# Where GpSimd forms the rounding remainders of keys and queries: by chunk in the projections, or by batch in attention's spread

### Which function is being tuned?

```python
x = x + jnp.tanh(g_xattn[0]) * _L0_xattn_ref(_layernorm(x), ctx, ctx, Wq, bq, Wk, bk, Wv, bv, Wo, bo)
x = x + jnp.tanh(g_ffn[0]) * _L0_ffn_ref(_layernorm(x), router_w, router_b, expert_up, expert_down)

def _L0_xattn_ref(Q, K, V, Wq, bq, Wk, bk, Wv, bv, Wo, bo):
    q = Q @ Wq.T + bq; k = K @ Wk.T + bk; v = V @ Wv.T + bv      # 16 heads of 8
    atten = jnp.einsum('bqhd,bkhd->bhqk', q, k) / np.sqrt(HID_DIM)
    atten = jnp.where(mask, -1e10, atten)                        # causal
    atten = jax.nn.softmax(atten, axis=3)
    return jnp.einsum('bhqk,bkhv->bqhv', atten, v).reshape(b, s, d) @ Wo.T + bo
```

### Which lines change?

The chunk-wise `split` is gone from the projection stage. `spread` now subtracts for its own batch: keys in place, queries straight into Qx, with the rounded queries copied beside them, and it waits for the keys' subtraction before it spreads them. VectorE does the same for batch 0. The wait for all subtractions before attention's loop becomes a wait for ScalarE's keys and queries.

```diff
@@ spread(b, p, used)
                 if used is not None:
                     pool.wait_ge(s_ps, used)
-                nc.gpsimd.tensor_copy(Qx[:, p, :, 0], QT[:, :, bass.ds(b * P, P)])
+                    pool.sem_inc(pool_went, 1)
+                at = bass.ds(b * P, P)
+                nc.gpsimd.tensor_tensor(KT[:, REST, at].bitcast(F32R), KT[:, REST, at], KT[:, LEAD, at],
+                                        ALU.subtract).then_inc(rest_ok, 1)
+                nc.gpsimd.tensor_tensor(Qx[:, p, REST, 0], QT[:, REST, at], QT[:, LEAD, at], ALU.subtract)
+                nc.gpsimd.tensor_copy(Qx[:, p, LEAD, 0], QT[:, LEAD, at])
+                pool.wait_ge(rest_ok, b + 1)
+                pool.sem_inc(pool_went, 1)
                 nc.gpsimd.tensor_tensor(Kx[:, p], ...)
...
-            def split(c):
-
-                at = bass.ds(c * CW, CW)
-                for t, ok, ready in ((KT, k_ok, c + 1), (QT, q_ok, c + 2)):
-                    pool.wait_ge(ok, ready)
-                    pool.sem_inc(pool_went, 1)
-                    nc.gpsimd.tensor_tensor(t[:, REST, at].bitcast(F32R), t[:, REST, at], t[:, LEAD, at],
-                                            ALU.subtract).then_inc(rest_ok, 1)
...
-            split(0)
-            with pool.Fori(1, NC - 1) as c:
-                split(c)
             pool.wait_ge(q_ps, NC - 1)
...
             spread(1, 1, None)
-            split(NC - 1)
-            pool.wait_ge(rest_ok, 2 * NC)
+            pool.wait_ge(k_ok, NC)
+            pool.wait_ge(q_ok, NC + 1)
...
             dve.wait_ge(q_ok, 2)
-            dve.wait_ge(rest_ok, 2)
             dve.wait_ge(mask_ok, 1)
-            nc.vector.tensor_copy(Qx[:, 0, :, 0], QT[:, :, 0:P])
+            nc.vector.tensor_tensor(KT[:, REST, 0:P].bitcast(F32R), KT[:, REST, 0:P], KT[:, LEAD, 0:P],
+                                    ALU.subtract).then_inc(rest_ok, 1)
+            nc.vector.tensor_tensor(Qx[:, 0, REST, 0], QT[:, REST, 0:P], QT[:, LEAD, 0:P], ALU.subtract)
+            nc.vector.tensor_copy(Qx[:, 0, LEAD, 0], QT[:, LEAD, 0:P])
+            dve.wait_ge(rest_ok, 1)
             nc.vector.tensor_tensor(Kx[:, 0], ...)
```

### What did one profiled run look like?

The page is one execution under the profiler, slowest core; times in us unless marked ns, Lnnn a source line. Parts: engine busy times, 40 slices in busy tenths (PEclk is TensorE's granted clock), DMA queues, the critical chain, the costliest instruction groups (busy, mean ns, idle before and its releaser), DMA issues.

```text
span 476.3 us, 14073 instructions
## 1 busy us (share of the span) xinstructions
PE 417.4 (88%) x4464; PEld 327.3 (69%) x4502; DVE 328.5 (69%) x1128; ACT 308.4 (65%) x890; POOL 259.5 (54%) x314
## 2 busy tenths in 40 slices
PE   2988799999999999999999998648999999999900
PEld 2554466666676666666666666547999999999900
DVE  3898365868788888788887987663655654554563
ACT  2677889889898888898888988362334334334300
POOL 5456842434368286584673844774556555555520
PEclk9999899999999999999999999777999999999975
DMA  4439300000000000000000000123333333232569
GB/s 132 129 90 276 121 1 3 2 2 1 3 20 30 1 31 18 13 30 6 24 24 6 31 14 32 54 86 90 93 106 93 93 100 102 76 92 74 154 178 294
DMA packets 43140, 32.43 MB, mean 68 GB/s; under 512 B 4465, under 2 KB 38770, under 8 KB 43106
## 3 DMA queue, kind: packets, MB, share of 16 engines
q1 hardware_dynamic: 38530, 22.30, 17.1%
q0 software_dynamic: 4576, 9.71, 5.9%
HBM read 18.50 MB, written 13.50 MB: 67 GB/s over the span
## 4 chain that ended last, share of the span: by engine, by line
PE 76%; DVE 8%; issue 4%; ACT 4%; DMA 3%; POOL 1%; SPq 1%; DVEq 0%; POOLq 0%; ACTq 0%
PE bank L1045 14%; PE bank L1172 13%; PE bank L1033 12%; PE bank L1023 12%; PE bank L1163 11%; PE bank L1019 5%; PE bank L1148 2%; ACT probs L536 2%; PE bank L1060 2%; DMA halves<-probs,ids 2%; PE bank L1053 2%; DVE rows_sb L645 1%; DMA KT<-halves 1%; SPq L323 1%; PE bank L1062 1%
## 5 line engine op out<-in xcount | busy, mean ns | idle before, releaser
L536 ACT ACTIVATE probs<-bank,nmax 128x128 f32<-128x128 f32 x512 | 143.8, 396 | 22.8 <-DVE nmax L683 22.8
L683 DVE TENSOR_REDUCE nmax<-bank 128x4 f32<-128x512 f32 x128 | 82.9, 686 | 37.7 <-PE bank L1023 34.8
L480 POOL DMA_INDIRECT halves<-probs,ids x75 | 72.6, 968 | 60.2 <-DVE probs L943 46.2
L617 ACT ACTIVATE rows_sb<-bank 128x384 f32<-128x384 f32 x100 | 49.1, 491 | 84.1 <-PE bank L1163 81.9
L415 POOL DMA_INDIRECT records<-record,places x64 | 63.3, 988 | 48.0 <-DVE places L807 32.0
L559 ACT COPY probsT<-bank 128x512 f32<-128x512 f32 x128 | 75.7, 619 | 7.7 <-PE bank L1033 6.1
L1172 PE MATMUL bank<-KT,rows_sb 128*128 128x128 f32 x600 | 71.1, 275 | 0.0
L1033 PE MATMUL bank<-ident,probs 128*128 128x128 f32 x512 | 71.0, 282 | 0.0
L1172 PEld LDWEIGHTS bank<-KT,rows_sb 128*128 128x128 f32 x600 | 69.0, 192 | 0.0
L1033 PEld LDWEIGHTS bank<-ident,probs 128*128 128x128 f32 x512 | 55.8, 142 | 17.9 <-issue 17.9
L1023 PE MATMUL bank<-Kx,Qx 32*128 32x512 f32 x384 | 61.8, 425 | 0.9
(11 more groups left out here) (164 smaller groups left out, 614.8 us busy)
## 6 DMA issues: line engine op xcount, KB each, us to landing
w_raw<-records SPq DMA_DIRECT2D x26, 207.0 KB
x_all<-in_x SPq DMA_DIRECT2D x8, 256.0 KB, 2.8
rows_sb<-in_ctx SPq DMA_DIRECT2D x8, 256.0 KB, 3.1
down_raw<-in_L_ffn_expert_down SPq DMA_DIRECT2D x1, 2048.0 KB, 15.8
QT<-halves SPq DMA_DIRECT2D x8, 256.0 KB, 5.7
KT<-halves SPq DMA_DIRECT2D x8, 256.0 KB, 5.1
out<-x_all SPq DMA_DIRECT2D x8, 256.0 KB, 4.3
records<-pad_rec SPq DMA_DIRECT2D x8, 207.0 KB, 2.9
```

The costliest lines, as they stand in the source:

```text
L480: nc.gpsimd.indirect_dma_start(halves[:, :], bass.IndirectOffsetOnAxis(ids[:, part:part + 1].bitcast(U32), 0), y[:, part, :], None).then_i ...
L536: e = nc.scalar.activation(probs[:, p, h], bank[g][:, (h - HG * g) * P:(h - HG * g + 1) * P], ACT.Exp, bias=nmax[:, p, h:h + 1])
L683: nc.vector.tensor_reduce(nmax[:, p, HG * g:HG * g + HG], bank[g][:].rearrange("p (h k) -> p h k", h=HG), AX.X, ALU.max, negate=True).then ...
```

### How long did it take before?

| | us |
|---|---|
| median of 3 runs | 481.87 (478.87 to 482.27) |
| the profiled execution, its own time | 479.37 |
| span of the profiled execution | 476.3 |

### Faster or slower?

Run time stayed within half a per cent, up by 0.38%.

| | runs | median us | lowest to highest |
|---|---|---|---|
| before | 22 | 480.82 | 478.87 to 482.53 |
| after | 22 | 482.02 | 481.16 to 483.54 |

The ratio of after to before is 1.0038, with a 95% interval of 1.0026 to 1.0051: 0.38% or 1.8 us slower (1.2 to 2.4), where a gain of 3.3 us had been forecast; the medians of the table are 1.2 us apart and the means 1.5, inside that interval. The profiled execution after took 482.12 us, span 479.9; the one before 479.37, span 476.3. The two traces are thus 3.6 us apart where the timed runs are about 1.8 apart, so sizes read from the traces have to be compared with the timed experiments.

A forecast was written before the change was run, and what follows sets the result against it. VectorE was taken to set the projection stage's chunk period, with GpSimd on the path only by holding it up. About 3.3 us gained over seven chunks, attention adding nothing: 481.9 - 3.3 = 478.6 us, range 475.5 to 482.0.

The forecast's parts named there:

- a gain of 3.3 us: Projection stage: mean chunk period falls from 4.56 us to about 4.1, about 3.3 us gained over seven chunks.
- VectorE's operations were held until GpSimd's subtraction ended: Projection stage: VectorE waits out GpSimd's subtraction; six L636 operations lose 4.1 us, L642 about 1 us more.
- seven chunk periods: Projection stage: the shorter period, about 4.1 us for 4.56, counted over seven chunks, about 3.3 us gained.
- stays off the path: Attention: GpSimd's spread grows about 0.9 us a batch, but over 2 us to spare keeps it off the path.
- strongest way to a slower end: Attention: longer GpSimd work holds VectorE's small operations ahead of the maxima, 0.2 us in 31 steps, 6 us, thus 484.6 us.
- fits nearly: Start of attention: VectorE's two small subtractions, about half a microsecond, nearly fit before the first scores, which wait for ScalarE until 48.86.

### Why was the prediction wrong?

The prediction was 478.6 us, a gain of 3.3 us; the change made the kernel 0.38% slower, 482.02 us. The main cause: GpSimd's operations hold up some of VectorE's short operations on SBUF, and the change took this hold out of the projection stage only to make it longer in attention, where VectorE's routing stands ahead of the maxima that ScalarE and TensorE wait for. With GpSimd's spread (its masked copy of a batch's keys, with the queries' copy) made 0.6 us longer in the kernel before, in just the two batches of four that run beside the routing, the kernel took 0.52% more (0.26 to 0.78); the same longer spread in the other two batches took 0.01% more (0.21 less to 0.24 more).

Point by point:

- That VectorE's operations were held until GpSimd's subtraction ended, was right. The six four-element operations fell from 858 ns to 171 ns each. With the subtraction taken out everywhere, its values replaced by zeros, the kernel was 2.6 us faster (0.55%, 0.36 to 0.75%), where 3.3 us had been forecast. The forecast counted seven chunk periods; the second chunk's was 5.25 us both in the kernel before and without subtraction, so that five became shorter, by about half a microsecond each. In the changed kernel the chunk period fell from 4.65 us over the last five chunks (19.94 to 43.18) to 4.15 us (20.60 to 41.36), near the 4.1 us forecast.
- That GpSimd's longer spread "stays off the path" in attention, was the step that failed. GpSimd's time was compared with its own deadline, the next buffer of spread keys, and that was met: GpSimd waited for scores and TensorE never for GpSimd. But an engine is on the path also by whom it holds up, which the prediction had just used for the projection stage. In the changed kernel three routing operations went from 0.25, 0.18 and 0.24 us to 1.01, 0.56 and 0.49 us, since GpSimd's longer spread, which used to end before or just as they began, now reached into them. Only the first of them, the rprob product, cost time: its step of the four went from 7.60 us to between 7.94 and 8.19, while the step with the other two, sel and comb, took 7.7 us for 7.8, as the maxima behind them had waited 0.33 us for TensorE before. Five chunks of attention took 156.25 us for 154.46: 1.8 us given back there alone, 0.36 us a chunk. The prediction did have the mechanism as its strongest way to a slower end, but as 0.2 us in each of 31 steps; it is 0.3 to 0.6 us in one step of each four.
- That the start of attention "fits nearly", was the second miss. VectorE's own two subtractions did fit: the first scores still waited for ScalarE. But GpSimd's spread of batch 1, now 2.95 us long (46.01 to 48.96) instead of 2.26 (47.91 to 50.17) and followed at once by a memset of 1.40 us, held gated_bias, which stands ahead of the first maxima: 2.05 us for 0.31. The first two maxima ended only with it, at 50.39. With gated_bias moved behind those maxima the changed kernel went from 1.0038 to 1.0015 of the kernel before, so this hold cost about 1.1 us, roughly, as the two intervals touch; the same move in the kernel before gave nothing (1.0010, 0.9990 to 1.0031).
- The sum by these sizes: 2.6 us gained in the projection stage (with a gated_bias of 1.20 us for 0.31 still in it), about 1.1 us lost at the start and 2.2 us lost in the steps with rprob (in the trace, from the fourth batch's first maxima to the last batch's, 215.70 us before and 217.92 after) make +0.7 us, and 1.8 us (1.2 to 2.4) was measured. About a microsecond is not placed; each of the two timed terms is uncertain by as much. The routing term is 2.5 us (1.2 to 3.7) when timed alone with a slightly smaller dose, for 1.3 us in that run's trace.

That this is one mechanism is read from ends that coincide: sel ended 0.05 us after GpSimd's copy, comb 0.05 us after GpSimd's addition, rprob 0.05 us after a copy, and gated_bias at 50.38 where the memset ended at 50.30. The Trainium skill, "SBUF — State Buffer", section "Who interferes with whom", says that VectorE and GpSimd share a port pair which the one that issues first holds for its whole instruction while the other blocks, and that it concerns VectorE in a two-port mode and, beside a GpSimd instruction that reads SBUF, VectorE with two SBUF inputs. The trace agrees in which operations were held: sel, comb and gated_bias (tensor_scalar, one SBUF tensor) and rprob (two), while the maxima and read-outs that read PSUM kept their times beside the same spreads (VectorE's 0.34 us read-out at 150.04 lies wholly inside a spread from 149.72 to 151.61). Not every operation on SBUF is held: beside the spread of 142.38 to 144.26 VectorE's batch statistics took 0.29 and 0.18 us, a sum 0.16 and a reciprocal 0.18, as before. How long an operation was held is less simple (last section).

What stays open: the changed kernel's second chunk of the projections took 6.2 us from values to values (14.38 to 20.60) against 5.25 us in the trace before (14.69 to 19.94). It is no cost of the change: four variants of the kernel before, with the same projection stage as it, show 5.6, 6.2, 6.4 and 6.6 us there, the changed kernel with gated_bias later 6.3, and the kernel without subtraction 5.25. In the changed kernel's trace TensorE's first products of keys were slower there; their pair took 1.91 us (from 13.17), against 1.33 us before (from 12.99) and 1.02 us in the next chunk of both. What makes the difference from run to run was not tried; it accounts for 1 us of the 3.6 us between the two traces.

### What carries over to other kernels?

When work is moved onto GpSimd, ask not only when its result is due but which short VectorE operations on SBUF will start while it runs. Here tensor_scalar operations and products of two SBUF tensors lasted to the end of the GpSimd instruction they met, or of the one behind it, and one of 0.3 us ahead of the first maxima took 2.05 us and cost about a microsecond. Then ask whether the engine behind has time to lose: the held sel and comb cost nothing, the held rprob 0.3 to 0.6 us. Taking GpSimd out of a stage bound by VectorE gained less than VectorE's held operations had in excess of their free time (about 5 us here), 2.6 us. If the work has to go somewhere, put it where VectorE reads PSUM or is idle: here half of the spreads could be made 0.6 us longer at a cost that the runs could not tell from nothing (1.0001, 0.9979 to 1.0024).

### What did the runs show of the hardware that was not expected?

A held VectorE operation does not always get in when the GpSimd instruction it met is over. rprob was held through the end of the spread (144.26) and through the copy behind it (144.49), and gated_bias through the end of a spread at 48.96 and a whole memset until 50.30. But in the kernel before, GpSimd's subtraction began at 50.12, just ahead of the end of the spread at 50.17, and gated_bias, begun at 49.94, ended at 50.25 all the same. The kernel before with the longer spread in every batch shows this again (spread until 50.78, subtraction from 50.74, gated_bias until 50.86). So a copy or a memset behind kept the hold up in these traces and a subtraction did not; why was not tried.

The hold also reached operations behind the held one that read only PSUM. The maxima behind gated_bias began at 48.97 and 49.57 and took 1.42 and 0.82 us instead of 0.69 and 0.68, ending with gated_bias; without subtraction, where a memset ended at 48.48 and gated_bias at 48.56, the first maximum took 0.98 us and ended at 48.56 too.

TensorE's granted clock at the start of attention differed between runs with the same wait. In the kernel before with GpSimd's spread made longer in the two batches of four away from VectorE's routing it was 1.00 (2.4 GHz) throughout; in the kernel before with gated_bias moved behind the first maxima it was at half (1.2 GHz) for most of 54 to 60 us, though in both the second round came 4.35 us after the first and TensorE was idle before it for about as long. Busy time by engine, clock, DMA share and GB/s in stretches of 2 us, first of the former, then of the latter:

```profile
54.00:56.00 2.00, 1.60 (x10) 0.81 (x11) 0.18 (x2) 2.00 (x9) 1.94 (x4) 1.00 0.00 0
56.00:58.00 2.00, 1.76 (x27) 1.32 (x27) 1.20 (x2) 1.81 (x7) 2.00 (x2) 1.00 0.00 0
58.00:60.00 2.00, 1.84 (x27) 1.21 (x28) 0.00 (x0) 2.00 (x9) 0.46 (x2) 1.00 0.00 0
```

```profile
54.00:56.00 2.00, 1.03 (x4) 0.23 (x4) 1.91 (x3) 2.00 (x10) 1.88 (x3) 0.55 0.00 0
56.00:58.00 2.00, 2.00 (x9) 1.25 (x10) 0.41 (x1) 0.89 (x4) 1.76 (x3) 0.50 0.04 12
58.00:60.00 2.00, 2.00 (x19) 1.64 (x21) 0.88 (x2) 1.09 (x3) 1.33 (x3) 0.50 0.00 0
```

From the first to the second pair of batch 1 the former took 5.14 us (54.40 to 59.54) and the latter 7.54 us (54.97 to 62.51), 2.4 us more beside the low clock. The changed kernel's trace stood at half the clock from 54 to 60 us and the kernel before's for about 3 us, and from the first to the second pair of batch 1 they took 7.89 and 6.34 us, 1.55 of the 3.6 us between the two traces. Whether the hold made the clock fall for longer, or whether this differs from run to run, was not settled. That the kernel before with gated_bias later had no hold ahead of its maxima and stood at half for as long speaks for the second. The timed runs, 1.8 us apart, show less than the two traces do.
